# Reordering TensorE's passes around the first group sums, with two pairs of filler matmuls

**Profiler page.** One profiled execution on the slowest core, in us unless ns is written; L12 is line 12 of the kernel. 1 busy time (PEld: TensorE's weight loads), 2 busy tenths in 40 slices (PEclk: granted clock), 3 DMA queues, 4 the chain that ended last, 5 costly groups with the idle time before them and its releaser, 6 DMA issues.

```text
span 300.1 us, 3403 instructions; the slowest of 8 cores (296.9 to 300.1 us)
## 1 busy us (share of the span) xinstructions
PE 293.1 (98%) x1289; PEld 242.0 (81%) x1289; DVE 214.3 (71%) x413; ACT 109.1 (36%) x165; POOL 4.7 (2%) x8
## 2 busy tenths in 40 slices
PE   8988999999999999999999999999999999999995
PEld 6766888888888888888888888888888888888885
DVE  3497969997689999997897423122899899972132
ACT  2544923122159554615600122222396257300000
POOL 0031000000000000001000000000000000000000
PEclk9995999999999999999999999999999999999999
DMA  7996613083000000005502610000000000036441
GB/s 190 306 334 223 154 35 126 2 230 119 0 3 0 1 2 0 0 0 146 136 1 76 171 35 0 0 2 0 0 0 2 1 0 3 0 92 135 112 82 70
DMA packets 9232, 20.93 MB, mean 70 GB/s; under 512 B 1024, under 2 KB 1280, under 8 KB 9216
## 3 DMA queue, kind: packets, MB, share of 16 engines
q1 hardware_dynamic: 9216, 20.72, 25.1%
HBM read 16.52 MB, written 4.19 MB: 69 GB/s over the span
## 4 chain that ended last, share of the span: by engine, by line
PE 91%; DMA 4%; DVE 3%; SPq 1%; ACT 0%; issue 0%; DVEq 0%
PE bank L360 29%; PE bank L395 27%; PE bank L371 15%; PE bank L329 15%; DMA aux<-w_vp 4%; PE bank L274 3%; PE bank L381 2%; DVE stats L543 2%; SPq L155 1%; DVE at_lo L518 0%; DVE m_lo L518 0%; ACT at_hi L418 0%; PE bank L270 0%; DVE mean_var L545 0%; DVE aux L762 0%
## 5 line engine op out<-in xcount | busy, mean ns | idle before, releaser
L360 PE MATMUL bank<-xn_hi,yz_hi 128*128 128x512 f32 x128 | 49.8, 389 | 0.0
L360 PE MATMUL bank<-xn_lo,yz_hi 128*128 128x512 f32 x128 | 49.8, 389 | 0.0
L360 PE MATMUL bank<-xn_hi,yz_lo 128*128 128x512 f32 x128 | 49.8, 389 | 0.0
L395 PE MATMUL bank<-at_hi,yz_hi 128*128 128x512 f32 x120 | 46.9, 391 | 0.0
L395 PE MATMUL bank<-at_lo,yz_hi 128*128 128x512 f32 x120 | 46.7, 389 | 0.0
L395 PE MATMUL bank<-at_hi,yz_lo 128*128 128x512 f32 x120 | 46.7, 389 | 0.0
L458 ACT ACTIVATE score<-bank,r_col 128x512 f32<-128x512 f32 x32 | 21.7, 686 | 37.6 <-PE bank L360 25.9
L518 DVE TENSOR_TENSOR at_lo<-score,at_hi 128x512 fp32r<-128x512 f32 (+1 forms) x37 | 28.1, 763 | 5.5 <-ACT at_hi L414 5.2
L463 ACT ACTIVATE score<-score 128x512 f32<-128x512 f32 x32 | 20.1, 627 | 25.5 <-DVE score L737 25.5
L476 ACT ACTIVATE yz_hi<-bank,u_col 128x512 fp32r<-128x512 f32 x16 | 11.0, 691 | 48.8 <-PE bank L329 48.8
L714 DVE TENSOR_TENSOR bank<-score,bank 128x512 f32<-128x512 f32 x24 | 16.7, 694 | 16.3 <-ACT score L458 15.8
(11 more groups left out here) (90 smaller groups left out, 431.2 us busy)
## 6 DMA issues: line engine op xcount, KB each, us to landing
x_in<-x SPq DMA_DIRECT2D x8, 512.0 KB, 10.5
aux<-x SPq DMA_DIRECT2D x16, 256.0 KB, 4.3
out<-aux SPq DMA_DIRECT2D x15, 256.0 KB, 3.1
score<-w_qk SPq DMA_DIRECT2D x4, 512.0 KB, 7.1
aux<-w_vp SPq DMA_DIRECT2D x3, 512.0 KB, 13.1
score<-wq_t SPq DMA_DIRECT2D x1, 1024.0 KB, 12.5
score<-wk_t SPq DMA_DIRECT2D x1, 1024.0 KB, 7.5
score<-wp SPq DMA_DIRECT2D x1, 1024.0 KB, 6.8
```

The costliest lines, as they stand in the source:

```text
L360: last = pe.matmul(acc(first + S0 + n)[:, :], l, r, start=(k == 0 and m == 0), stop=(k == CT - 1 and m == 2))
L395: last = pe.matmul(acc(first + V0 + n)[:, :], l, r, start=(k == 0 and m == 0), stop=(k == NT - 1 and m == 2))
```

**Starting point.**

| what | before |
|---|---|
| time, median of 3 | 301.39 us |
| time of the profiled execution | 301.87 us |
| its span, core 4 (the slowest) | 300.1 us, mean granted TensorE clock 0.989 |
| core 7 | 299.5 us, clock 0.989 |
| core 0 | 298.9 us, clock 0.994 |
| core 3 | 298.6 us, clock 1.000 |
| core 1 | 297.7 us, clock 1.000 |
| core 2 | 296.9 us, clock 0.998 |
| TensorE busy, core 4 | 293.1 us, 98% of the span |
| granted clock, core 4, 22 to 24 / 24 to 30 / 30 to 32 / 32 to 36 us | 0.95 / 0.50 / 0.84 / 1.00 |
| GpSimd's low part of N's second chunk, core 4 | starts at 19.53 us, takes 2.40 us |
| the same, core 3 | starts at 21.17 us, takes 2.40 us |

**Computes.**

```python
b, c, h, w = x.shape          # 16, 512, 32, 32
n = h * w
xg = x.reshape(b, G, c // G, n)                     # G = 8
mean = xg.mean(axis=(2, 3), keepdims=True)
var = xg.var(axis=(2, 3), keepdims=True)
xn = ((xg - mean) * jax.lax.rsqrt(var + EPS)).reshape(b, c, n)
xn = xn * gamma[:, None] + beta[:, None]
q = jnp.einsum('oc,bcn->bon', wq, xn) + bq[:, None]
k = jnp.einsum('oc,bcn->bon', wk, xn) + bk[:, None]
v = jnp.einsum('oc,bcn->bon', wv, xn) + bv[:, None]
attn = jax.nn.softmax(jnp.einsum('bci,bcj->bij', q, k) * scale, axis=-1)
out = jnp.einsum('bcj,bij->bci', v, attn)
out = jnp.einsum('oc,bcn->bon', wp, out) + bp[:, None]
return x + out.reshape(b, c, h, w)
```

**Change tried.** In N's first two chunks the loop is written out. The first low pass of the second chunk now stands ahead of the mean sum and the second one between the two sums; before, these were the first low pass between the sums and the second low pass behind both. Two matmuls on the warm-up constants (128x128 by 128x512, into `m_banks[1]`, whose content has been read out) stand before the first low pass, and two more between it and the mean sum.

```diff
-    WARM_UPS = 9
+    WARM_UPS, FILLERS = 9, 2
...
-            for k in range(2):
-                pe.wait_ge(vp_hi_ready, k + 1)
-                weight_pass(n_banks, VP, k, 0)
-                if k == 0:
-                    pe.wait_ge(vp_lo_ready, 1)
-                else:
-                    group_sum(0, 0)
-                    pe.wait_ge(vp_lo_by_pool, 1)
-                weight_pass(n_banks, VP, k, 1)
-                if k == 1:
-                    group_sum(0, 1)
-                weight_pass(n_banks, VP, k, 2)
+            pe.wait_ge(vp_hi_ready, 1)
+            weight_pass(n_banks, VP, 0, 0)
+            pe.wait_ge(vp_lo_ready, 1)
+            weight_pass(n_banks, VP, 0, 1)
+            weight_pass(n_banks, VP, 0, 2)
+            pe.wait_ge(vp_hi_ready, 2)
+            weight_pass(n_banks, VP, 1, 0)
+            pe.wait_ge(m_drained, 2)
+            for n in range(FILLERS):
+                pe.matmul(m_banks[1][:, :], warm[:, 0:P], warm, start=True, stop=True)
+            pe.wait_ge(vp_lo_by_pool, 1)
+            weight_pass(n_banks, VP, 1, 1)
+            for n in range(FILLERS):
+                pe.matmul(m_banks[1][:, :], warm[:, 0:P], warm, start=True, stop=True)
+            group_sum(0, 0)
+            weight_pass(n_banks, VP, 1, 2)
+            group_sum(0, 1)
```

**Predicted.** TensorE was taken to bound the kernel from y on: y at 32.95 us plus 265.3 gives 298.3 us against core 4's 300.1, so -1.8 us, to 299.6 us. Predicted 299.7 us, range 298.5 to 301.2.

**Effect.** Change in run time: -0.53%.

| what | before | after |
|---|---|---|
| time, median of 9 executions | 301.38 us | 299.70 us (299.22 to 300.47) |
| ratio after to before, 95% interval | | 0.9947 [0.9925, 0.9968] |
| time of the profiled execution | 301.87 us | 299.70 us |
| its slowest core's span | 300.1 us (core 4) | 297.9 us (core 0) |
| cores of it with a mean granted clock of 0.994 or less | 4 of 8 | 0 of 8 |

The change makes the kernel 1.7 us faster, about half a per cent; the interval lies clear of 1. In many executions of the experiments some pairs of cores ran at a granted clock near 0.81 for half of the span or more and had spans of 315 us or more, so that most of what follows is read from single cores with a mean granted clock of 0.98 or more, here called undisturbed.

The account below looks back on a forecast made before the run.

Parts of the forecast that it names:

- the idle time itself: TensorE's wait ahead of the mean sum, 2.10 us on core 4: claimed to be hidden behind the statistics.
- the lost clock: Behind core 4's idle time, granted clock 0.50 from 24 to 30 us: claimed to cost some 3.2 us.
- the slowest core after the change: Claimed to be one with late statistics, such as core 3: y at 32.95 us, span 298.3 us.
- VectorE's low parts of N's third and fourth chunk: Ahead of y, claimed to bind on core 3, ending at 28.96 and 31.14 us; y 0.35 us earlier.
- The eight matmuls: TensorE's work between the fourth chunk's low part and y, claimed to take 1.8 us.
- What the fillers cost: Ahead of the mean sum: up to 0.6 us delay where statistics come early, not on the slowest core.
- the core that the forecast was built on: Core 3, whose statistics come late and whose clock stayed at 1.00; y forecast at 32.95 us.
- The step from span to time: From the slowest core's span, 300.1 to 298.3 us, to the kernel's time: -1.8 us, to 299.6 us.
- the clock holds on all cores: Behind the gap before the mean sum, the granted clock was expected to hold on every core.

**Why the prediction was right, and where it was off.**

**The main cause.** Before, TensorE idled 1.2 to 2.5 us in one piece, waiting for VectorE's statistics ahead of the mean sum, and on four of the eight profiled cores its granted clock then fell from 1.00 to 0.50 (2.4 to 1.2 GHz): on core 4 from 24 to 30 us, where four matmuls took 2.06 instead of 1.18 us. That core's y, the first product with the image, started 11.1 us behind its mean sum, where it is 7.9 on a core whose clock held. The change keeps TensorE at work in most of this gap, and the clock stays at 1.00. Over all executions whose cores were recorded, of the undisturbed cores (those with a mean granted clock of 0.98 or more) 32 of 94 showed the loss before and none of 90 after. The time is that of the slowest of eight cores, so one fallen core can set it. Cores of before whose clock held took 296.95 us in the mean, those of the changed kernel 297.01: where there was no loss, there is no gain. The old order with filler matmuls ahead of the mean sum, and nothing reordered, has the gain as well: with four of them one execution took 298.99 us, though in others 3 cores (of 28 undisturbed in all) lost the clock, and with eight none of 26 did and one execution took 300.31 us, against 301.87 us of before on that chip, one execution too. So the kept clock is the cause, and the new place of the pass isn't needed for it.

The Trainium skill, page "TensorE: Matmul & The Clock Gate", section "What's actually happening", says that "the default state is throttled, and activity releases the throttle". The trace agrees: with work in the gap the clock stayed at 1.00 on core 4, and behind 2.10 us of idle time it fell to 0.50.

**Where the time was expected to come from: right.** The prediction had the idle time itself hidden behind the statistics and priced the lost clock at 3.2 us on core 4. After the change y starts 7.7 us behind the mean sum on that core instead of 11.1. In absolute time y came at 32.35 us there and not at the 31.2 to 31.5 of the prediction, as the statistics ended 0.95 us later in that execution (24.60 instead of 23.65 us).

**That the slowest core gains less than that: right.** The prediction took the slowest core after the change to be one with late statistics, whose clock had never fallen, and so forecast 1.8 us less for the slowest span. Measured: 300.1 to 297.9 us in the two profiled executions, and 301.38 to 299.70 us in the medians.

**How early y starts behind the sum: mechanism right, size close.** The prediction had VectorE's low parts of N's third and fourth chunk bind, and y 7.5 us behind the mean sum instead of 7.9. Measured 7.58 on core 0, where TensorE takes up its last eight matmuls 0.05 us after that low part ends. Counted from the end of the statistics the pass brought forward is worth less, 0.2 us: 7.75 us on the two cores where TensorE was in time, against 7.93 to 7.98 before. The eight matmuls were put at 1.8 us; from the start of the first to the start of y it is 32.54 - 30.61 = 1.93 us.

**What the fillers cost: wrong.** The prediction let the fillers hold the mean sum back by up to 0.6 us, only where the statistics come early, and not on the slowest core. On the slowest core after the change, core 0, the statistics ended at 24.07 and the mean sum started at 24.96, held back by 0.84 us beyond the usual 0.05, and all four fillers (0.9 us) stood ahead of it without a gap. On core 3 it was 1.57 us, more than the fillers take, since the pass brought forward stands ahead of the sum too. The step that failed is the guess that TensorE reaches this place as early, measured against the statistics, as in the one profile read: there it had 1.2 to 2.5 us to spare on every core, after the change it had no idle time at all there on core 0. Where TensorE is late, every filler is a delay: with the fillers doubled, the slowest core's sum came 2.7 us behind its statistics and the kernel took 300.73 us.

What makes TensorE late stands at the start of the kernel. On cores 0 and 3 after the change the first pass of the weight products took 2.05 us, on the other six 1.07 to 1.91 us, and the pass just before the first fillers started at 22.1 to 22.2 us instead of 19.2 to 20.6. In the profile before, cores 1, 3 and 6 were the slow starters (2.04 to 2.05 us for the first pass; the pass before the gap at 21.9 to 22.4 us instead of 19.6 to 21.0), and with the fillers doubled the three slow starters had the three longest spans, 298.5, 298.5 and 298.9 us. The profile prints a granted clock of 1.00 there, so that only the length of the first pass, that of one at 0.50, speaks for a low clock as the reason.

**That the total fell on the forecast: luck in part.** Against the held-back sum the statistics ended earlier on the slowest core, at 24.07 us instead of the 25.39 of the core that the forecast was built on. Together y started at 32.54 instead of 32.95 us, and the span was 297.9 instead of 298.3. The step from span to time erred the other way: 1.8 us were taken off the median of 301.39 us, but the span of 300.1 belongs to an execution of 301.87 us. In every execution on record the time is 1.7 to 1.9 us over the slowest core's span, so a span of 298.3 means 300.1 us and not 299.6. The two errors, of 0.4 and 0.5 us, cancel.

**That the clock holds on all cores: right**, for 90 of 90 undisturbed cores. What holds it is less than the change does: with the reordering alone and no filler matmul, 47 of 48 undisturbed cores kept the clock, and the one that didn't took 297.6 us.

**Open.** Whether the reordering alone beats the reordering with fillers, and by how much: no execution of it had all eight cores undisturbed, and on the chip where both ran their cores' means are 296.89 and 297.01 us. Why a gap costs one core its clock and not the next is not settled either.

**What to carry to other kernels.**

An idle gap of TensorE that lies wholly in the shadow of another engine can still cost time behind it: look at the granted clock in the slices after the gap, on every core, before calling the gap free. Put real work into the gap first, since it has to be done anyway; matmuls on constants stand in line ahead of whatever comes next, and delay it on a core where the gap isn't there. When a kernel's time is that of the slowest of eight cores, a loss that strikes a third of the cores strikes nearly every execution, so count cores over several executions and don't read a mechanism off one.

**What the runs showed of the hardware.**

The length of the gap alone doesn't decide on the clock. In the one profiled execution of before, cores with gaps of 2.48 and 2.51 us kept a clock of 1.00, and one with 1.80 us fell. That core, 5:

```profile
22.00:24.00 2.00, 0.20 (x3) 1.00 1.05 373
24.00:26.00 2.00, 2.00 (x9) 0.71 0.97 209
26.00:28.00 2.00, 2.00 (x6) 0.50 0.95 340
28.00:30.00 2.00, 2.00 (x10) 0.94 0.40 142
```

TensorE is at work again from 23.86 us, and the clock falls only behind that: the price is paid by work that comes after the gap, and not by the gap. The loss also comes in two sizes. In the profile of before y starts 9.5 to 9.6 us behind the end of the statistics on cores 0 and 5 and 11.1 on cores 4 and 7, against 7.9 to 8.0 on the four whose clock held. Over all its undisturbed cores it is a mean clock of 0.992 to 0.994 (27 cores, 298.36 us) or of 0.989 (5 cores, 299.66 us), against 296.95 us for cores without it. Of a kernel's first matmuls the Trainium skill, page "TensorE: Matmul & The Clock Gate", section "What's actually happening", says that the number of slow ones differs from run to run; the start of this kernel agrees, as its first pass took 1.07 to 2.05 us on the eight cores of one execution.
